# Weighted sums of masked attention tiles in halves of 64 queries

## The chip, the cores and the metric

The kernel runs on one core of a Trainium2 chip. The metric is the device time of one execution in microseconds (us).

## What is computed

One transformer layer on 4,096 tokens of width 256, all in float32 at its borders: attention with 16 heads of 16 dimensions, a residual and a layer norm, then a feed-forward layer of 1,024 hidden units with binarised weights, again a residual and a layer norm.

```python
q, k, v = l2norm(heads(x @ Wq.T)), l2norm(heads(x @ Wk.T)), heads(x @ Wv.T)
rel = pos[None, :] - pos[:, None]            # key minus query
mask = (rel < 0) | (rel >= 128)              # a query sees itself and the 127 keys after it
attn = softmax(q @ k.T - abs(rel) * slope[head], where not mask)
x = layernorm(x + heads_joined(attn @ v) @ Wo.T)
x = layernorm(x + gelu(x @ bin(w1).T + b1) @ bin(w2).T + b2)
```

## The kernel before

The tokens are cut into 32 blocks of 128. A query block meets keys in two tiles alone: its own block ("own"), where a key counts if it is at or after the query, and the next block ("near"), where a key counts if it lies before the query's place. Of an own tile the later 64 queries have nothing among the first 64 keys; of a near tile the first 64 queries have nothing among the later 64 keys.

Each engine runs a program of its own, written out by hand, and semaphores order them. The first stage goes block by block. In `step(i)` TensorE does, in this order:

1. scores of key block i for its 16 heads in four chunks of four heads; chunks 0 and 1 first (`scores`, L370). Each chunk takes two of four PSUM banks in turn, so chunk c waits for the exponential of two chunks before (`exp_done`). Its matmuls are 64 rows deep, two of them side by side;
2. the output projection of block i-4 (`project_out`, L433), the transposes of the strips of block i-3 (`turn_strips`, L417), the query and key projection of block i+3 (`project_qk`, L400), the transposes of the normalised rows of i-3 (`turn_rows`, L424), the value projection of i+1 (`project_v`, L409);
3. score chunks 2 and 3;
4. the weighted sums of block i-2 (`weighted_sum`, L390). For each head the stationary operand is the 128 keys by 17 columns (16 value dimensions and a column for the sum of the weights), the moving operand 128 keys by 128 queries. Four heads go to four groups of 32 partitions of one bank, and own and near tile are added up there: 32 matmuls in all, each of which appears as two instructions in the trace.

ScalarE takes the sums out of PSUM (`take_strips`, L645), takes exponentials of the scores chunk by chunk (L671), splits the queries and keys in high and low halves, squares them (L621), and takes the logarithm and exponential for the norms. VectorE normalises the rows (L926) and does the small steps of the norms. GpSimd sets the masked weights to zero (`cut_tile`, L1350, two tiles of 0.6 us a chunk) and makes the low halves. SyncE issues loads and a transposing transfer per block.

Steps 0 to 3 are written out, steps 4 to 23 are a loop of five passes with four steps each, steps 24 to 31 are written out again, and in them the second stage begins: signs of the weights on ScalarE (L710), halves of the first normalised rows on ScalarE and GpSimd (L735, L1400), first hidden units on TensorE (L530). The second stage then goes group by group (L530, L564).

PSUM has eight banks: queries and keys take banks 0 and 2 in turn, values and outputs bank 1, scores banks 3 to 6, the weighted sums and both kinds of transposes bank 7.

Of the kernel before, what the change touches and what calls it, by code (L numbers as in the profile page):

```python
# [12 lines left out]
ACT = mybir.ActivationFunctionType  # L13
AX = mybir.AxisListType

P = 128
# [3 lines left out]
NB = T // P  # L20
H = 16
HD = D // H
XS = 4
CH = 4
NC = H // CH
# [30 lines left out]
OWN_AT, NEAR_AT = (0, 4, 1, 5), (2, 3)  # L56
# [17 lines left out]

HIDDEN_BANKS = (2, 3, 4, 5, 6, 2, 3, 4, 7, 5, 6, 2, 3, 4, 7, 5)

FIRST_BANKS = (0, 2, 3, 4, 5, 6, 2, 3)
FIRST_BY_ACT = (1, 3, 5, 6, 7)


# [17 lines left out]
def count(sem_engine, sem, value):  # L102

    if isinstance(value, int) and value <= 0:
        return
    sem_engine.wait_ge(sem, value)
# [12 lines left out]
def build(nc, x, xT, wqkvT, woT, w1, w1T, b1c, w2T, b2, out):  # L119
    with ExitStack() as ctx:  # L120
# [3 lines left out]
        def sem(name):  # L124
# [38 lines left out]
        vdiag = sb("vdiag", [P, XS, H, HD + 1])  # L163
        vnext = sb("vnext", [P, XS, H, HD + 1])
        prob = sb("prob", [P, XS + 2, H, P])
        strips = sb("strips", [P, CH, P])
# [29 lines left out]

        ps = ctx.enter_context(nc.psum_tensor("ps", [P, 8, 512], F32))

        QK, VO, SC, OT = (0, 2), 1, 3, 7

        ZBANKS, LAST_ZBANKS = (0, 1, 0, 1), (0, 1, 2, 3)


        turned_at, bound_at, mean_at = ps[0:1, SC + 3, 0:P], ps[:, SC + 3, P:P + 1], ps[:, VO, 0:D]
# [12 lines left out]
        qkproj_done, sq_done, ss_done, newton, qkn_done = (  # L217
            sem(n) for n in ("qkproj_done", "sq_done", "ss_done", "newton", "qkn_done"))
# [3 lines left out]
        v_done, v_ready = sem("v_done"), sem("v_ready")  # L222
# [134 lines left out]
        def _(pe):  # L357
# [17 lines left out]
            def weighted_sum(q, c, slot, near=True):  # L375
# [16 lines left out]
                if c == NC - 1:  # L392
                    mm.then_inc(pv_done, 1)

            def project_qk(n, slot):

                pe.wait_ge(x_in[slot], (n - slot) * (32 // XS) + 16)
                count(pe, qkn_done, n - 1)
                for k in range(DC):
                    mm = nc.tensor.matmul(ps[:, QK[slot % 2], :], xt[:, slot, k, :], wqkv[:, k, 0:2 * D],  # L400
                                          start=(k == 0), stop=(k == DC - 1))
                mm.then_inc(qkproj_done, 1)
# [32 lines left out]
                mm.then_inc(wo_done, 1)  # L435

            def step(i, slot, out=True, strips=True, pv=True, next1=True, next3=True, both=True, early=False,
                     amid=None, before_rows=None, behind=None):
                par = slot % 2
                scores(i, 0, par, slot, both)  # L440
                scores(i, 1, par, slot, both)
                if out:
                    project_out(i - 4, i + 1)
                if strips:
                    turn_strips(i - 3)
                if amid:
                    amid()
                if next3:
                    project_qk(i + 3, (slot + 3) % XS)
                elif next1:  # L450
                    project_v(i + 1, (slot + 1) % XS)
                if before_rows:
                    before_rows()
                if strips:
                    turn_rows(i - 3)
                if next1 and next3 and not early:
                    project_v(i + 1, (slot + 1) % XS)
                scores(i, 2, par, slot, both)
                scores(i, 3, par, slot, both)
                if early:  # L460
                    project_v(i + 1, (slot + 1) % XS)
                if behind:
                    behind()
                if pv:
                    for c in range(NC):
                        weighted_sum(i - 2, c, (slot - 2) % XS)

# [107 lines left out]
            for n in range(5):  # L575
                step(NB - 8 + n, n % XS)
            step(NB - 3, 1, next3=False, amid=first_hidden)
            step(NB - 2, 2, next3=False, amid=lambda: hidden(0, 1, 0))
            step(NB - 1, 3, next1=False, next3=False, before_rows=means)
            pe.wait_ge(prep, 1)  # L580
            project_out(NB - 4, NB)
            turn_bound()
# [33 lines left out]
        def _(act):  # L616
# [22 lines left out]
                                     src[:, H:2 * H, :].unsqueeze(2).to_broadcast([P, H, 2, HD]),  # L639
                                     ACT.Copy).then_inc(hi_done, 1)  # L640

            def take_strips(q):
                act.wait_ge(pv_done, q + 1)
                count(act, otok_done, q)
                nc.scalar.activation(strips[:], ps[:, OT, :].rearrange("p (c t) -> p c t", c=NC),  # L645
                                     ACT.Copy).then_inc(strips_ready, 1)

            def take_rows(q):
                act.wait_ge(ot_done, q + 1)
# [2 lines left out]
                                     ACT.Copy).then_inc(ot_ready, 1)  # L652

            def step(i, slot, strips=True, next2=True, next3=True, ln=True, both=True, norm=True, high_first=False,
                     squares_first=False, amid=None, tail=None):
                par = slot % 2
                own, near = OWN_AT[slot], NEAR_AT[par]
                at = slice(near, own + 1, own - near) if par else slice(own, near + 1, near - own)

                def exps(c):  # L660
                    act.wait_ge(s_done, i * NC + c + 1)
                    if c == 0:
                        count(act, pv_done, i - 2)
                    banks = ps[:, SC + 2 * (c % 2):SC + 2 * (c % 2) + 2, :]
                    if both:
                        to = prob[:, at, CH * c:CH * c + CH, :].rearrange("p s h q -> p h s q")
                        scored = banks.rearrange("p b (t s q) -> p (b t) s q", t=2, s=2)
                    else:
                        to = prob[:, own, CH * c:CH * c + CH, :]
                        scored = banks.rearrange("p b (t q) -> p (b t) q", t=2)[:, :, 0:P]  # L670
                    nc.scalar.activation(to, scored, ACT.Exp, scale=QK_SCALE ** -2).then_inc(exp_done, 1)  # L671

                if strips:
                    take_strips(i - 3)
                if high_first:
                    high_halves(i + 2, par)
                exps(0)
                exps(1)
                if next2 and not high_first and not squares_first:
                    high_halves(i + 2, par)  # L680
                if next3:
                    squares(i + 3, 1 - par)
                if strips:
                    take_rows(i - 3)
                if squares_first:
                    high_halves(i + 2, par)
                if amid:
                    amid()
                exps(2)
                exps(3)  # L690
                if norm and (next3 or ln):
                    norm_of(i, next3, ln)
                if tail:
                    tail()
# [7 lines left out]
            def signs2(half):  # L702
                rows = slice(half * HC // 2, half * HC // 2 + HC // 2)
                act.wait_ge(w2_in, 16)
                nc.scalar.activation(sgn2[:, rows, :], w2_t[:, rows, :], ACT.Sign).then_inc(sgn_ready, 1)
# [70 lines left out]
            step(NB - 4, 0, tail=lambda: high_y(1, 0, 1))  # L776
            step(NB - 3, 1, next3=False, tail=lambda: high_y(1, 1, 1))
            step(NB - 2, 2, next2=False, next3=False, amid=lambda: signs2(0))
            step(NB - 1, 3, next2=False, next3=False, norm=False, amid=lambda: signs2(1))
            take_strips(NB - 3)  # L780
            norm_of(NB - 1, False, True)
            nc.scalar.preload_act_table_set("gelu_and_others")
# [703 lines left out]
```

## Time and profile before

| what | us |
|---|---|
| median of 3 runs | 374.52 |
| lowest and highest run | 374.47, 375.33 |
| the profiled execution | 373.77 |
| its span, first to last instruction | 372.1 |

The profiled execution is one run; its rows are set against its own time. The rest of 1.7 us lies around the span.

### The profile page before, as it was taken

Reading aid. Unit: us, or ns where it says so; the run is one execution under the profiler, and the core shown is the slowest. Engines: PE = TensorE matmul, PEld = TensorE weight load, DVE = VectorE, ACT = ScalarE, POOL = GpSimd, SP = SyncE. Lnnn points to the kernel's source line nnn. Section 1 sums busy time; section 2 is a strip of 40 time slices with the busy share of each in tenths; the row PEclk is TensorE's granted clock in tenths of the full one; section 3 lists DMA queues with packets and bytes.
Section 4 is the critical chain, followed back from the end, with each engine's and each line's share of the span. In section 5 each row is a group of like instructions: output and inputs, shape, how many; then the busy total and the mean of one; then the engine's idle time right before and its main releaser. Section 6 shows DMA issues by size and latency. Waiting matters only on the chain.

```text
span 372.1 us, 11970 instructions
## 1 busy us (share of the span) xinstructions
PE 356.9 (96%) x3933; PEld 243.1 (65%) x3933; DVE 321.4 (86%) x860; ACT 309.0 (83%) x539; POOL 274.0 (74%) x418
## 2 busy tenths in 40 slices
PE   8699999999999999999999999999999999999991
PEld 5555676667766766776676677675666666766771
DVE  4989788989898898989888988788788999999985
ACT  3588897888888898898899989797888888887863
POOL 1189999899899999899989999747554754764321
PEclk9999999999999999999999999999999999999998
DMA  7759644644454454567577663203303403403113
GB/s 222 153 122 159 168 116 88 131 95 114 104 121 88 109 125 101 127 154 156 114 167 132 158 115 63 54 3 60 58 0 58 114 23 92 114 36 78 58 57 113
DMA packets 99490, 38.31 MB, mean 103 GB/s; under 512 B 84736, under 2 KB 98432, under 8 KB 99328
## 3 DMA queue, kind: packets, MB, share of 16 engines
q1 hardware_dynamic: 99456, 37.89, 46.2%
q8 instruction: 17, 0.28, 0.3%
q14 instruction: 17, 0.14, 0.1%
HBM read 12.72 MB, written 4.19 MB: 45 GB/s over the span
## 4 chain that ended last, share of the span: by engine, by line
PE 77%; DVE 7%; ACT 5%; issue 3%; POOL 3%; DMA 2%; SPq 0%; DVEq 0%; POOLq 0%
PE ps L530 14%; PE ps L564 13%; PE ps L390 12%; PE ps L400 11%; PE ps L433 7%; PE ps L370 7%; PE ps L409 6%; PE ps L417 3%; POOL prob L1350 2%; ACT prob L671 2%; PE ps L424 2%; DMA qkT<-parts 1%; DMA wqkv<-in_wqkvT 1%; DVE nt_b L846 1%; DVE rnorm L848 1%
## 5 line engine op out<-in xcount | busy, mean ns | idle before, releaser
L1350 POOL TENSOR_SCALAR_AFFINE_SELECT prob<-prob 128x512 f32<-128x512 f32 x252 | 154.1, 646 | 16.3 <-ACT prob L671 16.0
L671 ACT ACTIVATE prob<-ps 128x1024 f32<-128x1024 f32 (+1 forms) x128 | 122.1, 1008 | 12.2 <-PE ps L370 12.1
L741 ACT ACTIVATE ps<-ps,bias,alpha 128x512 f32<-128x512 f32 x64 | 47.7, 750 | 16.2 <-PE ps L530 13.0
L530 PE MATMUL ps<-yT,sgn 128*128 128x512 f16 x256 | 61.1, 379 | 0.0
L400 PE MATMUL ps<-wqkv,xt 128*128 128x512 f32 x124 | 58.7, 596 | 1.1 <-DVE qkn L926 1.1
L1418 POOL TENSOR_TENSOR resid<-z,resid 128x256 f32 (+1 forms) x31 | 22.5, 724 | 46.5 <-DVE z L1152 46.5
L390 PE MATMUL ps<-prob,vdiag 128*17 128x128 f32 x1024 | 51.4, 274 | 0.0
L390 PE MATMUL ps<-prob,vnext 128*17 128x128 f32 x992 | 50.0, 273 | 0.0
L370 PE MATMUL ps<-qkT 64*128 64x256 f16 (+1 forms) x512 | 39.2, 270 | 3.0 <-DMA qkT<-parts 1.9
L530 PEld LDWEIGHTS ps<-yT,sgn 128*128 128x128 f16 x256 | 25.0, 98 | 22.6
L433 PE MATMUL ps<-wo,oT 128*128 128x256 f32 x128 | 36.2, 405 | 0.0
L1370 POOL TENSOR_TENSOR parts<-qkn,parts 128x512 f16<-128x512 f32 x30 | 34.9, 1162 | 0.0
L370 PEld LDWEIGHTS ps<-qkT 64*128 64x128 f16 x512 | 19.3, 94 | 23.0 <-issue 13.6
L409 PE MATMUL ps<-wqkv,xt 128*128 128x256 f32 x128 | 33.5, 384 | 0.0
L400 PEld LDWEIGHTS ps<-wqkv,xt 128*128 128x128 f32 x124 | 21.2, 190 | 17.3 <-issue 16.7
L390 PEld LDWEIGHTS ps<-prob,vdiag 128*17 128x17 f32 x1024 | 26.2, 97 | 7.5 <-issue 7.5
L564 PE MATMUL ps<-sgn,w 128*128 128x256 f16 x256 | 30.6, 273 | 0.0
L564 PE MATMUL ps<-sgn,prob 128*128 128x256 f16 x256 | 30.2, 273 | 0.2 <-DVE prob L1142 0.2
L564 PEld LDWEIGHTS ps<-sgn,w 128*128 128x128 f16 x256 | 25.1, 98 | 6.3
L564 PEld LDWEIGHTS ps<-sgn,prob 128*128 128x128 f16 x256 | 25.0, 98 | 5.9 <-DVE prob L1142 0.5
L390 PEld LDWEIGHTS ps<-prob,vnext 128*17 128x17 f32 x992 | 28.3, 98 | 0.0
L621 ACT ACTIVATE sq<-ps 128x512 f32<-128x512 f32 x32 | 19.0, 593 | 11.0 <-PE ps L400 7.0
(115 smaller groups left out, 681.7 us busy)
## 6 DMA issues: line engine op xcount, KB each, us to landing
xt<-in_xT SPq DMA_DIRECT2D x32, 128.0 KB, 2.1
resid<-in_x SPq DMA_DIRECT2D x32, 128.0 KB, 2.2
out_dram<-resid SPq DMA_DIRECT2D x7, 512.0 KB, 2.9
w<-in_w2T SPq DMA_DIRECT2D x1, 1024.0 KB, 8.7
w<-in_w1T SPq DMA_DIRECT2D x4, 256.0 KB, 3.2
w_nat<-in_w SPq DMA_DIRECT2D x4, 256.0 KB, 3.7
wqkv<-in_wqkvT SPq DMA_DIRECT2D x3, 256.0 KB, 4.0
qkT<-parts SPq DMA_TRANSPOSE x32, 4.3
```

The lines of the kernel that those rows point to most:

```text
L370: mm = nc.tensor.matmul(ps[:, SC + 2 * (c % 2) + hp, 2 * P * t:2 * P * t + wide], qkT[row, here, H // 2 + 2 * c + t, :], queries, start=Tr ...
L390: mm = nc.tensor.matmul(ps[32 * m:32 * m + HD + 1, OT, P * c:P * c + P], v, p, start=(n == 0), stop=(n == 1 or not near))
L400: mm = nc.tensor.matmul(ps[:, QK[slot % 2], :], xt[:, slot, k, :], wqkv[:, k, 0:2 * D], start=(k == 0), stop=(k == DC - 1))
L409: mm = nc.tensor.matmul(ps[:, VO, 0:D], xt[:, slot, k, :], wqkv[:, k, 2 * D:3 * D], start=(k == 0), stop=(k == DC - 1))
L433: mm = nc.tensor.matmul(ps[:, VO, D:2 * D], oT[:, k, :], wo[:, k, :], start=(k == 0), stop=(k == DC - 1))
L530: mm = nc.tensor.matmul(ps[:, bank, :], sgn1[:, c, P * k:P * k + P], yT[:, par, a, c, :, :], start=(m == 0), stop=(m == 2 * DC - 1))
L564: mm = nc.tensor.matmul(ps[:, banks[b], 0:D], hid[par][:, a, k, P * b:P * b + P], sgn2[:, k, :], start=(m == 0), stop=(m == 2 * HC - 1))
L671: nc.scalar.activation(to, scored, ACT.Exp, scale=QK_SCALE ** -2).then_inc(exp_done, 1)
L741: nc.scalar.activation(bank, bank, ACT.Gelu, bias=bias1[:, k:k + 1], scale=alpha1[:, k:k + 1]).then_inc(gelu_done, 1)
L1350: return nc.gpsimd.affine_select(out=at, in_=at, compare_op=ALU.is_ge, fill=0.0, base=-near, pattern=[[0, CH], [1 if near else -1, P]], ch ...
L1370: nc.gpsimd.tensor_tensor(parts[:, par, H:2 * H, 2:4, :], src[:, H:2 * H, :].unsqueeze(2).to_broadcast([P, H, 2, HD]), parts[:, par, H:2 * ...
L1418: nc.gpsimd.tensor_tensor(resid[:, m, :], z[:, b, :], resid[:, m, :], ALU.add).then_inc(zsum, 1)
```

## The change

The weighted sums of blocks 0 to 27 are taken in halves of 64 queries (`halved_sum`). The first 64 queries of all heads are summed in one bank, the later 64 in another. In a first part each head has a matmul of all 128 own keys with the first 64 queries, and one of all 128 near keys with the later 64 queries. In a second part the rest follows: the first 64 near keys with the first 64 queries, and the later 64 own keys with the later 64 queries, two matmuls of 64 rows on different halves of the rows, one after the other in the program. The other halves of the tiles hold zeros and are left out. That makes 64 matmuls of 64 columns a block in place of 32 of 128.

The second bank is the one of the two query-and-key banks that is free at that time, so the sums also wait for the normalised queries and keys that were in it (`qkn_done`). The banks are renumbered to put it beside the bank of the transposes: queries and keys in 5 and 7, values and outputs in 0, scores in 1 to 4, transposes in 6; all other uses of banks are renamed in the same way. `take_strips` reads the two banks in one instruction. Blocks 28 to 31 keep the old sums (`halved=False` in the last two steps, and the calls behind them).

```diff
-HIDDEN_BANKS = (2, 3, 4, 5, 6, 2, 3, 4, 7, 5, 6, 2, 3, 4, 7, 5)
+HIDDEN_BANKS = (7, 1, 2, 3, 4, 7, 1, 2, 6, 3, 4, 7, 1, 2, 6, 3)
-FIRST_BANKS = (0, 2, 3, 4, 5, 6, 2, 3)
+FIRST_BANKS = (5, 7, 1, 2, 3, 4, 7, 1)
...
-        QK, VO, SC, OT = (0, 2), 1, 3, 7
-        ZBANKS, LAST_ZBANKS = (0, 1, 0, 1), (0, 1, 2, 3)
+        QK, VO, SC, OT = (5, 7), 0, 1, 6
+        SUMS = (5, 6), (6, 7)
+        ZBANKS, LAST_ZBANKS = (5, 0, 5, 0), (5, 0, 7, 1)
...
+            def halved_sum(q, slot):
+                low, high = slice(0, P // 2), slice(P // 2, P)
+                after, (first_bank, last_bank) = (slot + 1) % XS, SUMS[slot % 2]
+                pe.wait_ge(v_ready, q + 2)
+                count(pe, ot_ready, q)
+                pe.wait_ge(qkn_done, q + 5)
+                for c in range(NC):
+                    pe.wait_ge(cut_ready, (q + 1) * NC + c + 1)
+                    cols = slice(P // 2 * c, P // 2 * c + P // 2)
+                    for h in range(CH * c, CH * c + CH):
+                        rows = slice(32 * (h % CH), 32 * (h % CH) + HD + 1)
+                        nc.tensor.matmul(ps[rows, first_bank, cols], vdiag[:, slot, h, :], prob[:, OWN_AT[slot], h, low],
+                                         start=(c == 0), stop=False)
+                    for h in range(CH * c, CH * c + CH):
+                        rows = slice(32 * (h % CH), 32 * (h % CH) + HD + 1)
+                        nc.tensor.matmul(ps[rows, last_bank, cols], vnext[:, after, h, :], prob[:, NEAR_AT[after % 2], h, high],
+                                         start=(c == 0), stop=False)
+                for c in range(NC):
+                    cols = slice(P // 2 * c, P // 2 * c + P // 2)
+                    for h in range(CH * c, CH * c + CH):
+                        rows = slice(32 * (h % CH), 32 * (h % CH) + HD + 1)
+                        nc.tensor.matmul(ps[rows, first_bank, cols], vnext[low, after, h, :],
+                                         prob[low, NEAR_AT[after % 2], h, low], start=False, stop=(c == NC - 1))
+                        mm = nc.tensor.matmul(ps[rows, last_bank, cols], vdiag[high, slot, h, :],
+                                              prob[high, OWN_AT[slot], h, high], start=False, stop=(c == NC - 1))
+                mm.then_inc(pv_done, 1)
...
-                if pv:
+                if pv and halved:
+                    halved_sum(i - 2, (slot - 2) % XS)
+                elif pv:
                     for c in range(NC):
                         weighted_sum(i - 2, c, (slot - 2) % XS)
...
-            def take_strips(q):
+            def take_strips(q, par=None):
                 act.wait_ge(pv_done, q + 1)
                 count(act, otok_done, q)
-                nc.scalar.activation(strips[:], ps[:, OT, :].rearrange("p (c t) -> p c t", c=NC),
-                                     ACT.Copy).then_inc(strips_ready, 1)
+                if par is None:
+                    to, summed = strips[:], ps[:, OT, :].rearrange("p (c t) -> p c t", c=NC)
+                else:
+                    to = strips[:].rearrange("p c (s t) -> p s c t", s=2)
+                    summed = ps[:, SUMS[par][0]:SUMS[par][0] + 2, 0:2 * P].rearrange("p s (c t) -> p s c t", c=NC)
+                nc.scalar.activation(to, summed, ACT.Copy).then_inc(strips_ready, 1)
```

## Rows read from the trace of the kernel before

**Rows 1.** The page: busy time by engine, and the chain that ended last.
```profile
PE 356.9 (96%) x3933; PEld 243.1 (65%) x3933; DVE 321.4 (86%) x860; ACT 309.0 (83%) x539; POOL 274.0 (74%) x418
...
PE 77%; DVE 7%; ACT 5%; issue 3%; POOL 3%; DMA 2%; SPq 0%; DVEq 0%; POOLq 0%
```

**Rows 2.** Windows view: steps 23, 26 and 27; window, length, busy time by engine.
```profile
180.03:187.29 7.26, 7.26 (x102) 5.04 (x99) 6.50 (x16) 6.30 (x12) 6.68 (x11) 1.00 0.69 151
...
199.83:207.09 7.26, 7.26 (x102) 5.04 (x98) 5.79 (x15) 7.12 (x14) 7.26 (x12) 1.00 0.68 147
207.09:214.67 7.58, 7.58 (x102) 4.98 (x98) 7.28 (x18) 7.11 (x13) 7.58 (x13) 1.00 0.61 143
```

**Rows 3.** The chain in order of time, 178 to 187 us: start, length, what.
```profile
178.23 1.87 PE ps L390 x64
180.10 0.54 PE ps L370 x8
...
181.70 0.44 PE ps L417 x4
...
185.49 1.87 PE ps L390 x64
```

**Rows 4.** Timeline of TensorE, 184.8 to 187.7 us: start, length, engine, what, count.
```profile
184.88 0.61 PE L370 MATMUL ps<-qkT 64*128 64x256 f16 x8
...
185.41 0.13 PEld L390 LDWEIGHTS ps<-prob,vdiag 128*17 128x17 f32 x8 [0.21 <-issue]
...
185.42 0.30 PE L390 MATMUL ps<-prob,vdiag 128*17 128x128 f32 x4
...
185.42 0.41 PE L390 MATMUL ps<-prob,vdiag 128*17 128x128 f32 x8
185.65 0.40 PE L390 MATMUL ps<-prob,vnext 128*17 128x128 f32 x8
...
186.96 0.40 PE L390 MATMUL ps<-prob,vnext 128*17 128x128 f32 x8
187.29 0.61 PE L370 MATMUL ps<-qkT 64*128 64x256 f16 x8
```

**Rows 5.** Groups by line and shape, whole run: count, busy us, mean ns.
```profile
L390 PE MATMUL ps<-prob,vdiag 128*17 128x128 f32 x1024 | 51.4, 274 | 0.0
...
L390 PEld LDWEIGHTS ps<-prob,vdiag 128*17 128x17 f32 x1024 | 26.2, 97 | 7.5 <-issue 7.5
```

**Rows 6.** Timeline of ScalarE, 172.7 to 188.2 us; in brackets idle time before it.
```profile
178.05 1.94 ACT L671 ACTIVATE prob<-ps 128x1024 f32<-128x1024 f32 x2 [0.54 <-PE ps L370]
...
180.28 0.58 ACT L645 ACTIVATE strips<-ps 128x512 f32<-128x512 f32 x1
...
185.31 1.94 ACT L671 ACTIVATE prob<-ps 128x1024 f32<-128x1024 f32 x2 [0.54 <-PE ps L370]
```

**Rows 7.** Timeline: scores of step 23, and of step 3 behind its exponentials.
```profile
180.03 0.50 PE L370 MATMUL ps<-qkT 64*128 64x256 f16 x5
...
31.88 1.93 ACT L671 ACTIVATE prob<-ps 128x1024 f32<-128x1024 f32 x2
...
33.85 0.11 PEld L370 LDWEIGHTS ps<-qkT 64*128 64x128 f16 x4 [0.24 <-ACT prob L671]
```

**Rows 8.** Timeline of GpSimd and VectorE, 172.7 to 188.2 us.
```profile
179.21 2.48 POOL L1350 TENSOR_SCALAR_AFFINE_SELECT prob<-prob 128x512 f32<-128x512 f32 x4 [0.36 <-ACT prob L671]
181.90 2.44 POOL L1350 TENSOR_SCALAR_AFFINE_SELECT prob<-prob 128x512 f32<-128x512 f32 x4 [0.22 <-ACT prob L671]
...
181.77 0.69 DVE L926 TENSOR_TENSOR qkn<-ps,rnorm 128x512 f32<-128x512 f32 x1
```

**Rows 9.** DMA queues of the run and of 71 to 186 us; the loop's branch.
```profile
q8 instruction: 17, 0.28, 0.3%
...
q14 instruction: 1, 0.01, 0.0%
...
L492 PEldq FUSED_REGOPS  x5: 68/68/68, 40.1 to 157.9; - x5
L492 PEldq COMPARE_BRANCH  x5: 76/208/243, 70.5 to 186.6; - x5
```

More of the change, by code:

```diff
@@ L437, in step @@
             def step(i, slot, out=True, strips=True, pv=True, next1=True, next3=True, both=True, early=False,
-                     amid=None, before_rows=None, behind=None):
+                     halved=True, amid=None, before_rows=None, behind=None):
                 par = slot % 2
@@ L577, in _ @@
             step(NB - 3, 1, next3=False, amid=first_hidden)
-            step(NB - 2, 2, next3=False, amid=lambda: hidden(0, 1, 0))
-            step(NB - 1, 3, next1=False, next3=False, before_rows=means)
+            step(NB - 2, 2, next3=False, halved=False, amid=lambda: hidden(0, 1, 0))
+            step(NB - 1, 3, next1=False, next3=False, halved=False, before_rows=means)
             pe.wait_ge(prep, 1)
@@ L654, in step @@
             def step(i, slot, strips=True, next2=True, next3=True, ln=True, both=True, norm=True, high_first=False,
-                     squares_first=False, amid=None, tail=None):
+                     squares_first=False, halved=True, amid=None, tail=None):
                 par = slot % 2
@@ L673, in step @@
                 if strips:
-                    take_strips(i - 3)
+                    take_strips(i - 3, 1 - par if halved else None)
                 if high_first:
@@ L778, in _ @@
             step(NB - 2, 2, next2=False, next3=False, amid=lambda: signs2(0))
-            step(NB - 1, 3, next2=False, next3=False, norm=False, amid=lambda: signs2(1))
+            step(NB - 1, 3, next2=False, next3=False, norm=False, halved=False, amid=lambda: signs2(1))
             take_strips(NB - 3)
```

## The prediction

> **What bounds the kernel now.** I read the page first: TensorE is busy for 96% of the span, and the chain of work that ended last is 77% TensorE [rows 1]. An average over stages does not say what one stage pays, so next I cut one attention step out with the windows view: of 7.26 us TensorE is busy for all 7.26, GpSimd for 6.68, VectorE for 6.50, ScalarE for 6.30 [rows 2]. Inside a step the chain is unbroken TensorE work; the weighted sums are 1.87 us of 7.26 [rows 3]. So TensorE sets the step, but with only 0.6 to 1.0 us below it. Two questions follow: what the new sums cost TensorE, and what is next when TensorE gives time back.
>
> **What a weighted sum costs now.** One block is 16 heads times two key tiles, 32 matmuls, and each fp32 matmul shows as two TensorE instructions (1,024 for 32 blocks of 16 heads) [rows 5]. Eight of them (four heads) start every 0.22 us: 185.42, then 185.65 [rows 4]. Four start almost at once: the first four span 0.30 us where one lasts 0.274, so their starts lie within 0.03 us [rows 4, 5]. A group of four therefore takes 0.109 us, and 16 groups make 1.74 of the 1.87 us. The other 0.13 us is the change of array shape: the last score matmul starts at 185.22 (184.88 + 0.61 - 0.27), its pair spacing of about 0.11 us ends at 185.33, and the sums begin at 185.42 [rows 4]; after the sums the same gap comes again.
>
> **The new sums, part by part.**
> First part: 32 matmuls of 128 rows and 64 queries, 64 instructions, 16 groups of four. A group's price is not in the trace. Its bounds: half of today's, 0.055 us, if columns set it; today's 0.109 us if something per instruction does. Weight loads last 0.097 us [rows 5] but run ahead under the matmuls, and four starts fit into 0.03 us, so I take 0.056: 16 x 0.056 = 0.90 us.
> Second part: 32 matmuls of 64 rows, 64 instructions, eight side by side at best. Bounds: 8 x 0.056 = 0.45 us if the row halves run together, 16 x 0.109 = 1.74 us if they neither run together nor get shorter. The scores are the nearest row: two 64-row halves start together there, eight matmuls in 0.54 us [rows 4], so I take 0.45.
> Between the parts the array changes shape once more: 0.09 us by the gap just read, and nothing at the least; I take 0.10 with its first weight load.
> Sum: 0.13 + 0.90 + 0.10 + 0.45 = 1.58 us against 1.87, a relief of 0.29 us per step. The upper ends make 0.13 + 1.74 + 0.10 + 1.74 = 3.71, a loss of 1.84. It applies to 28 blocks (0 to 27); the last four keep the old sums.
>
> [...]
>
> **Who else pays.** ScalarE copies the strips from two banks with as many elements. The copy lasts 0.58 us and ends at 180.86 [rows 6]; the chain has the transposes that need it at 181.70 [rows 3]. Bounds: no longer than now, or twice 0.58; up to some 0.5 us more is covered. I take nothing. The new wait for the normalised queries and keys: that row ends at 182.46 [rows 8], the sums begin at 185.42, so 2.9 us cover it; the sums and the next scores would queue behind it. The renumbered banks keep their order of reuse throughout, so the second stage keeps its waits: nothing. The same strips, transposes and transfers are issued from the same queues.
>
> **Where the relief stops.** Scores of a step's second chunk reuse the banks of the previous step's fourth chunk, so they wait for its exponential (`exp_done`). Follow the ring: the third exponential begins at 178.05, the fourth ends at 179.99 [rows 6]; the second chunk's scores begin at 180.26 (the fifth matmul starts at 180.03 + 0.50 - 0.27) [rows 7]; TensorE then works without a gap to the third chunk's scores, and the next third exponential begins at 185.31 [rows 6], 5.05 us later. Only 0.27 us of the ring is slack. Where such a wait really binds, in an early step, the exponentials end at 33.81 and the score's load starts at 33.85 [rows 7]: about 0.05 us, to which I add 0.015 for the load that no longer hides. So the ring can't turn faster than 1.94 + 0.065 + 5.05 = 7.055 us, and a step wins 0.20 us, not 0.29. This holds for any sum between 1.2 and about 1.67 us, which makes the forecast firm against small errors in the group price. What is late next is TensorE itself, waiting some 0.1 to 0.2 us between first and second score chunk. GpSimd still fits: it idles 0.36 + 0.22 us a step [rows 8].
>
> Which steps win? Of the 20 loop steps, four end in a jump back. There TensorE's sequencer needs a register operation, a branch of 0.21 us at the median and another 0.07 before it can issue scores [rows 9]; today a deep queue of slow matmuls covers that, but the queue now drains about four times as fast in the second part. I count 0.3 us exposed, so these four win nothing and may lose 0.03 each. Sixteen win. Step 24, still relieved, wins too. In steps 25 to 27 GpSimd has its share of the second stage as well: in the windows of 26 and 27 it is busy for 7.26 of 7.26 and 7.58 of 7.58 us [rows 2]. I count all three as its steps, and they win nothing. Steps 28 and 29 win. In total 19 x 0.20 = 3.8, less 0.1: 3.7 us.
>
> The profiled execution took 373.77 us (span 372.1 and 1.7 around it), so 370.1. The median of the runs is 0.75 us above it, which gives 370.8 us.
>
> **The rivals.**
> *The feed is too slow.* Today 128 instructions (loads and matmuls) pass in 1.74 us, 13.6 ns each; the new sums ask for 7 ns, then 3.5 ns. For: nothing in the trace shows that rate sustained. Against: eight loads and four matmuls start within some 0.04 us when they are queued [rows 4]. At 6.4 ns for each of 256 the relief is gone (1.64 + 0.23 = 1.87); at 7 ns a step loses 0.15, 28 x 0.15 = 4.2, 378.7 us. So 372.5 to 379.
> *The row halves take turns.* Both halves write the same partitions of two banks, and 32-column tiles in row halves are not in this trace. Then part two costs 0.90, the sum 2.03, a step loses 0.16: 28 x 0.16 = 4.5, 379 us. Against: the scores' halves run together [rows 4].
> *Slower: the loop's code no longer stays on chip.* From 71 to 186 us program queue q8, which I take for that of TensorE, the longest program (17 packets of 16 KB in all, about 1.05 us each by its 0.3% of 16 engines), fetches nothing, so the loop's body is kept [rows 9]. It has 4 x 98 load and matmul pairs, 784 instructions; the new one has 1,296. If that is past what is kept, each of four jumps waits for a fetch: decisive from about 1 us a jump; at 1.5 to 2.5 us it costs 6 to 10, and less the 3.7 won that is 377 to 381 us. [...]
> *Slower: groups don't shrink.* If four starts keep 0.109 us, part one costs 1.74, part two 0.87, the sum 2.84: 28 x 0.97 = 27, 402 us. [...] For: the load of a group is issued only when the group before it starts and lasts 0.097 us. Against: the first matmuls start within 0.01 us of their load [rows 4, 7].
> *More is won.* If the ring were looser than I read it, 23 x 0.29 = 6.7 us, 367.8.
>
> **How the numbers follow.** Chances: forecast 0.63 (369.3 to 372.3 with the bounds of the exposed jumps and of the wait), slow feed 0.12, halves in turn 0.05, code 0.07, groups that don't shrink 0.10 (0.06 and 0.04), more won 0.03. The time is that of the forecast, 370.8. The range leaves out the groups that don't shrink, the gain beyond the ring, and the far ends of the other three: 368.8 to 378.5. A change below 0.3%, 1.1 us, can't be told from none. Faster: 0.63 + 0.03 + 0.03 of the slow feed = 0.69; same: 0.07, from the feed and the code; slower: 0.24.
>
> **What would show it.** Right: in the loop four new matmuls every 0.056 us, then eight; sums of about 1.6 us; a step of 7.05 us; TensorE waiting on the exponential ahead of the second scores; steps 25 to 27 unchanged. Wrong: sums above 1.87 us, gaps at the jumps back over 0.5 us, fetches by the program queue inside the loop, strips over 0.9 us.

## The result, and the profile after

| | before | after |
|---|---|---|
| median of the runs | 374.77 us (4 runs, 374.47 to 375.33) | 380.57 us (4 runs, 378.33 to 382.98) |
| the profiled execution | 373.77 us, span 372.1 | 382.19 us, span 380.5 |
| mean granted clock in it | 0.996 | 0.987 |

The ratio is 1.0154 (95% interval 1.0101 to 1.0207): 1.5% slower, 5.8 us by the medians, where 370.8 us and a gain were forecast. In `after` the scores stand at L372, the first part of the sums at L409 and L413, the second at L419 and L421, the projections at L430, L439 and L463, the exponentials at L707, the strips' copy at L682.

Page of `after`: busy time by engine, clock by slice, TensorE's program queue, and the chain.
```profile
PE 358.5 (94%) x5725; PEld 243.2 (64%) x5725; DVE 321.3 (84%) x860; ACT 309.5 (81%) x539; POOL 274.4 (72%) x418
...
PEclk9989999999999999999998999999999999999998
...
q8 instruction: 23, 0.38, 0.4%
...
PE 84%; DVE 5%; issue 4%; ACT 4%; DMA 1%; DVEq 0%; SPq 0%
```
Against [rows 1]: TensorE is busy 1.6 us longer in a span 8.4 us longer, so it stands idle for 6.8 us more. "Issue", time in which it waited for nothing that the profile shows, stands where none could be expected. Against [rows 9]: the program queue brought 23 packets for 17. The compiled program of TensorE has 6,079 instructions in 389,056 bytes, against 4,530 in 289,920, so 64 bytes each; every packet of q8 in the traces has 16,384 bytes, or 256 instructions, so the programs are 23.7 and 17.7 packets long.

Windows view of `after`: a loop step, a loop step with the jump back at its end, steps 24 to 27, and 3.4 us of step 0. Columns: window, length, busy time of PE, PEld, DVE, ACT, POOL, clock, DMA.
```profile
117.33:124.49 7.16, 7.16 (x168) 4.95 (x162) 6.40 (x17) 6.29 (x13) 6.67 (x11) 1.00 0.51 110
124.49:132.02 7.53, 7.25 (x169) 4.95 (x162) 6.47 (x17) 6.63 (x14) 7.04 (x11) 1.00 0.51 110
189.82:198.92 9.10, 7.32 (x162) 5.03 (x164) 7.86 (x20) 7.52 (x15) 8.49 (x14) 1.00 0.57 131
198.92:207.77 8.85, 8.85 (x170) 5.90 (x163) 4.39 (x13) 6.52 (x11) 5.39 (x9) 0.81 0.52 107
207.77:215.30 7.53, 7.53 (x168) 4.90 (x163) 6.38 (x16) 7.12 (x15) 7.19 (x12) 1.00 0.82 138
215.30:223.78 8.48, 7.39 (x168) 4.99 (x163) 7.87 (x18) 7.81 (x17) 8.48 (x14) 1.00 0.51 98
19.40:22.80 3.40, 3.40 (x14) 1.52 (x12) 1.65 (x4) 1.91 (x5) 3.17 (x5) 0.53 0.08 15
```
Against [rows 2]: a loop step takes 7.17 us, 0.09 less than the 7.26 of before, and not 7.05. A loop step with the jump takes 7.53, 0.27 more. Step 24 takes 9.10 us, with TensorE busy for 7.32 of it. In step 25 the granted clock fell to 0.50 for 3.4 us, from 200.08 us on (0.81 over the step); it did so in step 0 too, from 19.17 us on.

The chain of `after` in order of time: a loop step, then step 24, then the end of step 4.
```profile
122.24 0.54 PE ps L372 x8
122.79 0.24 PE ps L409 x8
123.02 0.11 PE ps L413 x8
...
123.80 0.16 PE ps L419
...
124.17 0.08 PE ps L419 x2
...
124.57 0.54 PE ps L372 x7
```
```profile
196.32 0.16 PE ps L419
...
196.80 1.75 issue
198.55 0.21 PE ps L421
...
201.82 2.61 PE ps L430 x4
```
```profile
49.10 2.21 issue
51.31 0.61 PE ps L372 x8
```
Against [rows 3, 4]: the first part does what was forecast, eight matmuls in 0.11 us, so four in 0.056. But in the middle of the sums of step 24 TensorE stands for 1.75 us, and 2.21 us behind those of step 4. The projection behind the first (201.82) then takes 2.61 us where 1.72 are usual: until 203.49 us the granted clock is 0.50.

DMA view of `after`, the loop from its second pass on (74.5 to 195.5 us), then 195.5 to 198.5 us.
```profile
q14 instruction: 1, 0.01, 0.0%
```
```profile
q8 instruction: 1, 0.02, 3.2%
```
In the loop q8 fetches nothing, as before. Just ahead of the end of the stop of step 24 one packet of it arrives: its record starts at 195.61 us, the sums go on at 198.55. Each of the five stops of this trace (2.42, 0.75, 1.98, 1.31 and 1.67 us) ends 2.3 to 2.9 us after such a packet began.

Where the time of the profiled executions went, by step (after less before): steps 0 to 3 +0.45 (the clock fall in step 0, partly made good); steps 4 to 6 +1.84; loop steps 7 to 23 +0.05 (twelve times -0.09, four jumps of +0.27 to +0.31); steps 24 to 29 +5.87; what lies ahead of step 0 and the second stage the rest of 8.4. The profiled execution of `after` is one of its two slower ones (382.19 and 382.98 us, against 378.33 and 378.95), so these sums are its own and not those of the median.

### The profile page after: what moved, and what is told of

Same layout as the page of the kernel before. It is cut to its first block, busy times and chain, and to the rows that moved or that the text cites. A ratio compares the mean times of both kernels' runs of the same rounds, so it can differ in the third digit from the quotient of the medians.

```text
span 380.5 us, 15591 instructions
## 1 busy us (share of the span) xinstructions
PE 358.5 (94%) x5725; PEld 243.2 (64%) x5725; DVE 321.3 (84%) x860; ACT 309.5 (81%) x539; POOL 274.4 (72%) x418
## 4 chain that ended last, share of the span: by engine, by line
PE 84%; DVE 5%; issue 4%; ACT 4%; DMA 1%; DVEq 0%; SPq 0%
PE ps L562 14%; PE ps L430 13%; PE ps L596 13%; PE ps L372 8%; PE ps L463 8%; PE ps L439 7%; PE ps L409 4%; PE ps L447 4%; PE ps L419 4%; PE ps L413 3%; PE ps L454 2%; PE ps L421 2%; ACT prob L707 2%; DMA qkT<-parts 1%; PE ps L503 1%
## 5 line engine op out<-in xcount | busy, mean ns | idle before, releaser
L707 ACT ACTIVATE prob<-ps 128x1024 f32<-128x1024 f32 (+1 forms) x128 | 122.1, 1009 | 14.1 <-PE ps L372 13.9
L430 PE MATMUL ps<-wqkv,xt 128*128 128x512 f32 x124 | 60.3, 610 | 1.1 <-DVE qkn L962 1.1
L372 PE MATMUL ps<-qkT 64*128 64x256 f16 (+1 forms) x512 | 39.2, 271 | 5.9 <-issue 2.2
L463 PE MATMUL ps<-wo,oT 128*128 128x256 f32 x128 | 36.6, 408 | 0.0
L372 PEld LDWEIGHTS ps<-qkT 64*128 64x128 f16 x512 | 19.6, 94 | 23.6 <-issue 16.0
L439 PE MATMUL ps<-wqkv,xt 128*128 128x256 f32 x128 | 34.1, 390 | 0.0
L430 PEld LDWEIGHTS ps<-wqkv,xt 128*128 128x128 f32 x124 | 21.7, 194 | 17.8 <-issue 17.5
L946 DVE TENSOR_REDUCE ss<-sq 128x32 f32<-128x512 f32 x32 | 21.9, 686 | 7.8 <-ACT sq L653 6.9
L1436 POOL TENSOR_TENSOR yparts<-resid,yparts 128x256 f16<-128x256 f32 (+1 forms) x32 | 21.2, 682 | 8.7 <-ACT yparts L771 8.6
L409 PE MATMUL ps<-prob,vdiag 128*17 128x64 f32 x896 | 27.3, 220 | 0.0
L463 PEld LDWEIGHTS ps<-wo,oT 128*128 128x128 f32 x128 | 21.7, 189 | 8.6 <-issue 6.5
```

The source lines that it names most:

```text
L372: mm = nc.tensor.matmul(ps[:, SC + 2 * (c % 2) + hp, 2 * P * t:2 * P * t + wide], qkT[row, here, H // 2 + 2 * c + t, :], queries, start=Tr ...
L409: nc.tensor.matmul(ps[rows, first_bank, cols], vdiag[:, slot, h, :], prob[:, OWN_AT[slot], h, low], start=(c == 0), stop=False)
L439: mm = nc.tensor.matmul(ps[:, VO, 0:D], xt[:, slot, k, :], wqkv[:, k, 2 * D:3 * D], start=(k == 0), stop=(k == DC - 1))
L463: mm = nc.tensor.matmul(ps[:, VO, D:2 * D], oT[:, k, :], wo[:, k, :], start=(k == 0), stop=(k == DC - 1))
```

## The experiments

Two theories stood against each other. *Code*: TensorE waits for its own instructions wherever dense code is run for the first time. *Sums*: the new sums, the shared banks or the other engines' work cost the time where they stand. Beside that: why a loop step wins 0.09 us and not 0.20, and what a jump costs. Except where a diff says otherwise, the kernels are `after`.

### The new sums in the loop alone, or in the straight-line steps alone

```diff
 # in the loop alone: steps 2 and 24 to 29 keep the old sums
-            step(2, 2, out=False, strips=False, early=True)
+            step(2, 2, out=False, strips=False, early=True, halved=False)
...
-                step(NB - 8 + n, n % XS)
+                step(NB - 8 + n, n % XS, halved=False)
...
```


> The new sums in steps 3 to 23 alone (the step ahead of the loop and the loop); steps 2 and 24 to 29 sum as before. TensorE's program is 5,177 instructions, against 6,079 with the whole change and 4,530 before. Theory 'code': TensorE waits for its own instructions where the program is run for the first time, and there alone; then the stalls of steps 24 to 28 go (1.84 + 1.60 + 0.27 + 0.90 + 1.56 = 6.2 us in the profiled executions) while those of the loop's first pass stay (2.2 and 0.6 us in steps 4 and 5): 374.5 to 377 us. Rival 'sums': the new sums or the shared banks cost time wherever they stand; 21 of 28 blocks keep them, so three quarters of the 5.8 us stay: 379 us.

```diff
 # in the straight-line steps alone: step 3 and the loop keep the old sums
-                    step(t * XS + 4 + n, n)
+                    step(t * XS + 4 + n, n, halved=False)
...
```


> The new sums in step 2 and steps 24 to 29 alone; the loop and step 3 sum as before. 5,432 instructions. Theory 'code': the stalls of steps 24 to 28 stay, since these steps take 345 instructions in some 7.2 us each time they are run and are run once: 4 to 6 us over the kernel before, 379 to 381 us. Rival 'sums': a quarter of the loss stays, 376 us. If the clock falls by itself and not behind a stall: no drop here ahead of step 24.

In the loop alone: 376.71 us (376.22 to 377.39), ratio 1.0047 (1.0031 to 1.0063). In the straight-line steps alone: 379.10 us (377.65 to 379.47), ratio 1.0094 (1.0075 to 1.0114). Seven blocks lose more than 21: *sums* falls, *code* holds. The loop of the second kernel has the new banks with the old sums and its steps take 7.258 us as before, so the renamed banks cost nothing there. But the stops did not stay where they were: with the sums in the loop alone they came in steps 6 and 7 (1.12 and 0.51 us) instead of 4 and 5; in the other kernel steps 24 and 25 now won their 0.09 us, and both stops (2.05 and 1.78 us) came in step 26.

Windows view of the kernel with the new sums in the straight-line steps alone, the beginning of step 26.
```profile
202.30:204.30 2.00, 0.26 (x4) 0.07 (x2) 1.64 (x5) 1.16 (x5) 2.00 (x5) 1.00 0.65 170
204.30:206.00 1.70, 1.68 (x9) 1.15 (x9) 0.61 (x1) 1.20 (x2) 0.52 (x2) 0.56 1.18 218
206.00:208.00 2.00, 2.00 (x8) 1.62 (x8) 0.00 (x0) 1.56 (x3) 2.00 (x4) 0.52 0.13 24
```
TensorE stands for 1.8 us at full clock, and 0.2 us after it has begun to work again (204.32) the clock is granted at 0.50 for 3.4 us: here the fall follows the stop, and makes it dearer by some 1.7 us (step 26 takes 12.53 us, 5.36 over the 7.17 of step 25, and the two stops are some 3.7 of these).

### Steps 24 to 27 as a sixth pass of the loop, and the jump moved

```diff
-            with pe.Fori(0, (NB - 12) // XS) as t:
+            with pe.Fori(0, (NB - 8) // XS) as t:
...
-            for n in range(5):
-                step(NB - 8 + n, n % XS)
+            step(NB - 4, 0)
```


> The whole change, and TensorE runs steps 24 to 27 as a sixth pass of its loop instead of as code of their own; 4,759 instructions, the other engines are untouched. Theory 'code': no TensorE code is fetched between the loop's first pass and step 28, the stalls of steps 24 to 27 go, a fifth jump back costs 0.36 us: 375 to 377.5 us, and step 28 may still wait for code. Rival 'sums' or a rival in which step 24 stalls for the other engines' work (signs, second-stage blocks that begin there): no change, 380 us.

```diff
 # the same, and the jump stands behind project_qk (head: scores 0 and 1 up to project_qk; rest: what follows)
+            step(4, 0, rest=False)
...
-                    step(t * XS + 4 + n, n)
+                    step(t * XS + 4 + n, n, head=False)
+                    step(t * XS + 5 + n, (n + 1) % XS, rest=False)
```


> As the sixth pass of the loop, and the jump back stands behind the projection of queries and keys (four matmuls of 512 columns, 1.88 us) instead of behind the sums. Theory 'jump': a jump is dear only behind the sums, where TensorE has little queued; here it is covered, each loop step wins its 0.09 us, and the five jumps cost nothing: 1.5 to 2 us less than the sixth pass alone, 373 to 375.5 us. If a jump costs 0.3 us wherever it stands: the same as the sixth pass alone.

The sixth pass: 378.65 us (377.82 to 381.55), ratio 1.0117 (1.0085 to 1.0149); with the jump moved 378.44 us (376.56 to 381.19), ratio 1.0085 (1.0057 to 1.0113). Both are above what was expected, but for a reason that the traces name. Steps 24 to 27 no longer stop (7.17 us for step 24), so it is not the work there that stops them; yet the first pass keeps its stops (2.42 and 0.47 us, then 2.16 and 1.76), step 28 still has one of 1.73 in the first of the two, step 8 has one of 1.81 in the second, and the clock fell once in step 0 in both profiles (to 0.50 for 3.4 us). In the second it fell once more, to 0.50 for 3.4 us, 1.0 us after the end of the stop of step 4. The jump behind the projection costs 0.09 us instead of 0.36; the 1.5 us or more that this was to save do not show in the medians, and the stop of step 8 and the second fall of the clock are this kernel's alone:

Windows view of the kernel with the jump moved: a loop step, and the one with the jump in it.
```profile
106.78:113.95 7.17, 7.17 (x168) 4.95 (x163) 6.41 (x17) 6.41 (x13) 6.67 (x11) 1.00 0.53 116
113.95:121.20 7.25, 7.25 (x168) 4.97 (x162) 6.82 (x17) 6.43 (x13) 6.63 (x11) 1.00 0.52 107
```

### The same work, at another place of the program

```diff
             keep_warm(WARM_AGAIN)
+            for n in range(32):
+                nc.tensor.matmul(ps[0:32, SC, 0:4], mean_ones[0:32, 0:32], mean_ones[0:32, 0:4], start=True, stop=True)
```


> The whole change, and 32 tiny matmuls (32 rows, 32 weights, 4 columns; 128 instructions, half of 256) ahead of step 0, where TensorE waits for a transfer. Theory 'code, in pieces of 256 instructions': TensorE again stops only where the matmul stands at 0.79 of a piece of the program, so it stops at other places of the work, 128 instructions earlier in it: the two stalls of steps 4 and 5 go and come in steps 6 and 7 instead (1.1 and 0.5 us, as with the new sums in the loop alone), those of steps 24, 27 and 28 move too. Rival 'work' (the stalls belong to what the steps wait for): the same steps stall as without the tiny matmuls.

379.70 us (2 runs), ratio 1.0133 (1.0102 to 1.0164). Steps 4 and 5 now run without a stop; the stops are in steps 6, 7, 25 and 26, of 1.73, 0.51, 1.82 and 1.49 us, and the clock fell to 0.50 for 3.4 us, 1.2 us after the end of the third. Weight loads in the timeline of this kernel, with the idle time before them in brackets:
```profile
65.87 0.09 PEld L419 LDWEIGHTS ps<-prob,vnext 64*17 64x17 f32 x1 [1.69 <-issue]
...
206.12 0.09 PEld L421 LDWEIGHTS ps<-prob,vdiag 64*17 64x17 f32 x1 [1.78 <-issue]
...
216.09 0.09 PEld L421 LDWEIGHTS ps<-prob,vdiag 64*17 64x17 f32 x1 [1.44 <-issue]
```
The trace of `after` has 5,725 matmul records, as many as its program executes: 2,941 are compiled, 648 of them in the loop of five passes and 192 in the second stage's loop of two. In each kernel of the list the two numbers agree (3,985 instructions: 4,701 of both), so each record has its place among the compiled instructions. This is the list of stops by that place (first matmul after the stop, its number from the program's start, and the rest of that number by 256):

```
kernel                      instr.  stop us (number, rest)
the whole change            6,079   2.42 (1227, 203)  0.75 (1483, 203)  1.98 (2507, 203)  1.31 (3531, 203)  1.67 (3787, 203)
loop alone                  5,177   1.12 (1739, 203)  0.51 (1994, 202)
straight-line steps alone   5,432   2.05 (2251, 203)  1.78 (2508, 204)
sixth pass                  4,759   2.42 (1227, 203)  0.47 (1483, 203)  1.73 (2507, 203)
sixth pass, jump moved      4,759   2.16 (1227, 203)  1.76 (1483, 203)  1.81 (2250, 202)
shifted                     6,207   1.73 (1995, 203)  0.51 (2250, 202)  1.82 (3019, 203)  1.49 (3275, 203)
alternating (below)         3,985   2.96 (970, 202)   2.09 (1483, 203)
alternating, moved (below)  4,145   none
```
All rests lie between 202 and 204, some 53 instructions ahead of a multiple of 256; no other gap above 0.25 us lies in the sums of these kernels or behind them, apart from the jumps. So a piece of 256 instructions (one packet of q8) has nearly run out; why TensorE stands 53 instructions ahead of its end and not at it, no run shows. That the work is not the cause is shown: the tiny matmuls alone moved the stops.

### Old and new sums in turn, and the same moved

```diff
 # sixth pass; the old sums ahead of the jump and in all straight-line steps
-                    step(t * XS + 4 + n, n)
+                    step(t * XS + 4 + n, n, halved=(n % 2 == 0))
...
```


> New sums only in the loop's first and third step, old sums ahead of the jump back and in all straight-line steps, and steps 24 to 27 as a sixth pass of the loop; 3,985 instructions. Theory 'code, feed and jump': no stall for code is left (8.7 us between two requests), no jump is exposed, each of 12 steps wins 0.09 us: 1.1 us less than the kernel before, 373.9 us. Rival: the stalls of the loop's first pass stay in part, then no gain: 375 to 376 us.

```diff
             keep_warm(WARM_AGAIN)
+            for n in range(40):
+                nc.tensor.matmul(ps[0:32, SC, 0:4], mean_ones[0:32, 0:32], mean_ones[0:32, 0:4], start=True, stop=True)
```


> The alternating kernel with 40 tiny matmuls (160 instructions) ahead of step 0, so that the piece boundaries fall 101 and 70 instructions into the new sums of steps 4 and 6 instead of 5 and 230; nothing else differs. In the whole change and in its shifted form, boundaries 17 to 133 instructions into the sums were passed without a stop, those from 146 on were not. Theory 'code': both stops of the alternating kernel (2.96 and 2.09 us in steps 4 to 6) go and the 12 steps keep their 0.09 us: 373.4 to 374.2 us, 3.5 to 4 us less than the alternating kernel and about 1 us less than the kernel before. Rival 'work': the stops belong to the alternation of old and new sums, 377.7 us as before the move.

> The kernel before, with steps 24 to 27 as a sixth pass of TensorE's loop (control for the two kernels above). The kernel before shows no stop at a piece boundary and its jumps are covered by the old sums: no change, 374.2 to 375.2 us. If the straight-line steps cost it something after all, up to 1 us less.

In turn: 377.65 us (376.40 to 379.18), ratio 1.0076 (1.0053 to 1.0100). My expectation had taken the mean time between requests and not where the pieces end: of this kernel, one piece consists of nothing but the new sums of step 4. TensorE's timeline behind them:
```profile
49.10 0.22 PE L421 MATMUL ps<-prob,vdiag 64*17 64x64 f32 x1
52.06 0.61 PE L372 MATMUL ps<-qkT 64*128 64x256 f16 x8 [2.74 <-issue]
```
Moved by 160 instructions, and otherwise the same: 374.78 us (374.13 to 377.51), ratio 1.0009 (0.9993 to 1.0026). No stop is left, 2.9 us are back, and that is the plainest proof of the cause. The gain over the kernel before that was hoped for is not there. The twelve steps do win their 0.09 us (7.166 against 7.258), but steps 26 to 29 lose 0.4 us of it, where GpSimd is busy nearly all the time ([rows 2]); 0.2 us are lost there in the control below too. The profiled execution, 377.24 us and the second slowest of twelve, lost more elsewhere: its step 0 begins 2.8 us later than in the kernel before, at 20.28 us, behind a wait for the first transposing transfer, and the clock fell to 0.50 for 3.4 us in step 0. How much of this is in the median is not known. The control, the kernel before with the sixth pass, gave 374.53 us (374.02 to 375.42), ratio 0.9995 (0.9986 to 1.0005): no change, as expected. So none of the versions beats the kernel before.

### The pace of the second part

The first, second and fourth of these kernels start from the one with the new sums in the loop alone; the third is the moved alternating kernel with the second one's edit.
```diff
 # 32 queries in the second part instead of 64
-                    cols = slice(P // 2 * c, P // 2 * c + P // 2)
+                    cols = slice(P // 2 * c, P // 2 * c + P // 4)
...
-                                         prob[low, NEAR_AT[after % 2], h, low], start=False, stop=(c == NC - 1))
+                                         prob[low, NEAR_AT[after % 2], h, 0:P // 4], start=False, stop=(c == NC - 1))
...
```


> The kernel with the new sums in the loop alone, and in these the second part's matmuls take 32 queries instead of 64 (left out: the second part's share for the other half of the queries); as many instructions as before. Theory 'feed': the second part waits for its instructions (one load and matmul every 16.5 ns in its later half), so half the columns change nothing: a loop step without a jump stays at 7.17 us, the sums at 1.78 us from their first matmul to the next score. Rival 'columns' or 'shape': the second part is limited by what the array does, 0.2 us or more go, until the ring through the fourth exponential holds the step at 7.06 us.

```diff
 # the second part twice
-                for c in range(NC):
+                for turn, c in [(turn, c) for turn in range(2) for c in range(NC)]:
...
```


> The same kernel with the second part of the sums issued twice (its share is added twice, so the sums are not the reference's): 128 more instructions a loop step, 64 more load and matmul pairs. Theory 'feed': 64 x 16.5 ns = 1.06 us more, a loop step of 8.2 us. If eight at a time side by side set it, as the prediction had it: 0.45 us more, 7.6 us. If the row halves took turns: 0.9 us, 8.1 us.

> The moved alternating kernel, and in its new sums the second part is issued twice (its share is added twice). The loop is 1,344 instructions, as long as the one that was kept on the chip, so that here the cost of 64 more load and matmul pairs shows without fetches, in steps 8 to 22 that were 7.166 us. If pairs of one eight start 7 ns apart as in the first half of the second part: 0.45 us more, 7.62 us. If TensorE is given one pair every 9.4 ns, as the last half of the second part shows: 0.60 us, 7.77 us. If 16.5 ns a pair: 8.22 us.

```diff
 # the four matmuls of one row half first
...
                                          prob[low, NEAR_AT[after % 2], h, low], start=False, stop=(c == NC - 1))
+                    for h in range(CH * c, CH * c + CH):
+                        rows = slice(32 * (h % CH), 32 * (h % CH) + HD + 1)
                         mm = nc.tensor.matmul(ps[rows, last_bank, cols], vdiag[high, slot, h, :],
...
```


> The new sums in the loop alone, and in their second part the four matmuls of one row half come before the four of the other, instead of in turn; the same instructions. If the pace of the second part is set by how fast instructions come: no change, a step of 7.17 us, sums of 1.78 us. If it hangs on neighbours being of different row halves: eight starts take 0.11 us instead of 0.056, up to 0.45 us more. If the turns themselves cost the 0.2 us that the sums take over the forecast: down to the ring, 7.06 us.

*32 queries*: 375.3 us in one run. The loop step fell to 7.07 us, the sums to 1.68 to 1.70, so the first theory as I had put it was wrong: columns do count. The records show where. The first 32 of the second part's 64 starts took 0.23 us with 64 queries and 0.16 with 32; the last 32 took 0.36 and 0.31, mostly in beats of 16.5 ns with two loads and two matmuls each, in both kernels. And the forecast's ring came into view:

Windows view, one loop step of the kernel with 32 queries; then ScalarE's third and fourth exponential, and TensorE's next scores, in its timeline.
```profile
110.04:117.12 7.08, 7.08 (x170) 4.81 (x163) 6.23 (x17) 6.34 (x12) 6.70 (x12) 1.00 0.51 109
```
```profile
108.26 1.94 ACT L707 ACTIVATE prob<-ps 128x1024 f32<-128x1024 f32 x2 [0.54 <-PE ps L372]
...
110.04 0.61 PE L372 MATMUL ps<-qkT 64*128 64x256 f16 x8
```
The fourth exponential ends at 110.20 and the fifth of the eight score matmuls starts 0.07 us later (0.07 to 0.11 in other steps), where `after` has 0.18 and the kernel before 0.27. The weight load ahead of it starts 0.05 us behind the exponential, the distance of [rows 7], and 0.09 us later in the step than in `after`, so the load does wait. The matmul does not yet: it starts 0.10 to 0.11 us behind the fourth in all these kernels, and the step fell by 0.10 us, as much as the sums did. The ring was forecast at 7.055 us; the step has come down to it, and whether it would hold the step there no run shows.

*Twice*: 450.8 us in one run, some 50 us past the largest expectation (376.7 + 21 x 1.06 = 399): the loop, now 1,860 instructions that touch eight pieces of 256, was not kept on the chip. DMA view of 75 to 240 us, then the chain at a jump back:
```profile
q8 instruction: 33, 0.54, 1.4%
```
```profile
213.24 5.64 issue
```
Each pass fetches its code again: 4.7 to 5.9 us at a jump, and three more stops of 1.7 to 2.6 us. For the pace of the sums it says little.

*Twice, with a loop of 1,344 instructions* (386.49 us in one run, with two stops in its first pass): here the loop is kept, and the pace shows. Windows view, the same step with the second part twice, and once (the moved alternating kernel):
```profile
93.87:101.64 7.77, 7.77 (x230) 5.55 (x228) 6.63 (x17) 6.61 (x13) 7.19 (x12) 1.00 0.49 102
```
```profile
103.82:110.99 7.17, 7.17 (x166) 4.95 (x163) 6.45 (x16) 6.32 (x12) 6.60 (x11) 1.00 0.51 110
```
64 more pairs cost 0.60 us: 9.4 ns a load and matmul, neither 7 nor 16.5. *Row halves one after the other*: 376.44 us in one run, step 7.17 us, sums 1.78 us; no change, so the order of neighbours is not what sets the pace.

## Why the prediction was wrong

**The step that failed most: the code.** The rival "the loop's code no longer stays on chip" asked only about the jump back, and that fear was unfounded: nothing is fetched in the loop from its second pass on (no packet of q8 from 74.5 to 195.5 us). Its chance of 0.07 was my estimate; no run had shown how much code is kept. But the same argument belonged to all code that is run once, and for that the sum of 370.8 us has no term: the fetch of straight-line code, and of a loop's first pass, stood at nothing without a reason. [rows 9] showed that q8 brings the program in packets of 16 KB. A step before holds some 210 instructions, and a packet is a step and a quarter, about 9 us; with the new sums a step holds 337, of which 256 pass in 1.8 us. In `after` a stop ends 2.3 to 2.9 us after its packet starts, and in this first run of the code the packet starts 0.9 to 6.2 us after the piece before it was entered (counted 53 instructions ahead of what runs). That is too late in two ways. Ahead of the stops of steps 4 and 27 the piece, mostly sums, passed in 1.6 and 2.8 us; ahead of those of steps 5, 24 and 28 it took 6.4 to 6.8 us, but its packet started only after 4.7 to 6.2. In the kernel before, pieces took 7.9 us and more up to step 28, and none ended in a stop. Steps 4 to 6 lose 1.84 us by this (1 us less than the two stops, because in the kernel before step 6 is 0.9 us longer than its neighbours, behind a wait for VectorE, and that went); the stops of steps 24, 27 and 28 come to 4.96 us, and the clock fall behind the stop of step 24 to some 1.7 more (step 25 takes 8.85 us for 7.17). How much code is kept on the chip, the runs show from two sides alone: a loop of 1,348 instructions in six pieces was kept, one of 1,860 in eight was not.

**The sum of 1.58 us.** Measured, from the first sum to the next score: 1.78. First part and change of shape came as forecast (the second part's first start lies 1.02 us behind the first part's, against 0.90 + 0.10), and the strips' copy stayed at 0.59 us. The mis-sized term is the second part, 0.45: its starts take 0.62 us. The first half keeps the 0.056 us for eight; then there is a pause of some 0.08 us, and from there about 9.4 ns for each load and matmul (as 64 more of them cost), nearly the same with half the columns and the same in another order. The row halves do run side by side (eight starts in 0.056 us, where a matmul lasts 0.22). This is the price of the rival of the slow feed, at 4.7 ns an instruction and not at 6.4: it takes the relief from 0.29 to 0.09 us. Whether instructions come at that pace, or the weight loads, which are as many, hold it, was not tested. The rival in which groups don't shrink fell: the 128 starts of a block take 1.64 us, 13 ns each (the mean before was 27 ns).

**The ring.** Not reached, and so not shown: at 0.09 us of relief TensorE is still later than the exponential. With 32 queries the weight load waited for it, at the distance that was forecast, but the step was still as long as TensorE's own work.

**The jump.** The mechanism was right (behind slow matmuls the jump costs 0.09 us), the size not: 0.36 us exposed in place of 0.3, on a step that wins 0.09 and not 0.20, so that a jump loses 0.27 us and not 0.03. Twelve steps win 1.08 us and four jumps take 1.1 back: the loop, for which the change was costed, comes out even.

**Steps 25 to 27.** Right: together 22.10 us before, and 21.99 to 22.20 in the four kernels with new sums among them and neither a stop nor a clock fall there (the sixth pass, the same with the jump moved, both alternating ones).

**What stays open.** What makes TensorE request the next piece when it does: for each stop of the list, the packet had begun less than 2.7 us before TensorE got there, but it had begun anywhere from 0.8 to 7.6 us after the piece before was entered. Open too are the pause in the second part, what sets the pace behind it, and the clock's fall in step 0, which came in six of the fourteen profiles, with old sums and with new ones in steps 2 and 3, and in each ahead of the first new sums. Also how much of the moved alternating kernel's 12 x 0.09 us would be left without that fall and without its late step 0.

## What to carry to other kernels

Count a change's instructions as well as its columns: code that was run for the first time came in packets of 256 instructions here, each of 0.9 to 1.7 us in `after`. Where 256 instructions that had not run before passed in less than 3 us, TensorE waited for the next ones every time here, and in pieces that took from 3 to 8.5 us some of the time. Read it from "issue" in the chain, beside a packet of the program queue; if a few idle instructions ahead move the stop, as 128 of them did here (and 160 made it go), it is the code. In a loop that was kept, the dense matmuls won 0.09 us a step (7.17 for 7.26), and the jump back cost 0.09 us behind slow matmuls and 0.36 behind the sums. In straight-line code alone they cost more than they won (ratio 1.0094), and so did those in the loop with its first pass (1.0047).

## What the hardware showed that I had not expected

- 27 stops in ten kernels (those of the table, and two each in three of the four last experiments) at the same place modulo 256 instructions, 0.26 to 2.96 us each.
- A loop of 1,348 instructions in six pieces of 256 was kept; one of 1,860 in eight was fetched anew in each pass, 74 us dearer in 21 steps than with the second part once.
- Between step 0 and the end of the program the granted clock fell only in kernels with stops, each time to 0.50: once for 3.4 us in four profiles, 0.2 to 1.5 us after TensorE had begun to work again behind a stop of 1.8 to 2.2 us, and six times in the kernel whose loop was not kept, four of them while TensorE still stood. Other stops as long, one of 2.96 us among them, had no fall behind them.
- 64-row tiles of 17 columns by 64 queries start 7 ns apart for the first 32 matmuls, and 9.4 ns apart as a lasting pace.
